# Moving the LayerNorm root ahead of the gather of the old state on GpSimd's queue, in the edge stage of a GNN kernel

## The chip, the cores and the metric

The kernel runs on one core of one Trainium2 chip. The metric is device time in microseconds. The kernel before was timed three times: 3722.71, 3725.80 and 3727.59 us, median 3725.8 us. Every row shown below comes from one profiled execution of it, and its times count from the start of that execution's span.

## The reference

One layer of a graph attention network with pre-normalisation. `x` has 100000 rows of 256, there are 25000 edges `src[e] -> dst[e]`, sorted by `dst`, and every node has an edge to itself besides (8 heads of 32 values):

```
h   = relu(layernorm(x))
xp  = h @ W                                   # 8 heads x 32
e   = leaky_relu(a_src(xp)[src] + a_dst(xp)[dst], 0.2)
alpha = softmax of e over the edges that share dst
out = segment_sum(alpha * xp[src], dst) + bias + h
y   = relu(layernorm(out) * ln_g + ln_b) @ W1 + b1 -> relu -> @ W2 + b2
result = x + y
```

(The ReLU stands between the two products of the last network; the LayerNorm has an epsilon of 1e-5.) The edges are sparse: most nodes have none but their own.

## The kernel before, in words

The program has four stages, one behind the other. The first loads and folds weights and begins to fill a table in memory of 272 floats per node (256 of message, 8 of softmax weight, 8 of maximum). The second finds edges of one tile that share a destination and ends the fill. **The edge stage**, which the change touches, walks over the 25000 edges in 196 tiles of 128 (`C` = 196): it gathers the rows of `x` of both ends of each edge, normalises them, forms scores and messages, merges them with what the table already holds for that destination, and writes the merged rows back. The node stage then reads `x` and the table in 196 tiles of 512 nodes and runs the dense network on each.

The edge stage is a software pipeline written out by hand. Each engine runs `step` once per step s, and in it does its share of several tiles: `at(k)` is the tile with the number s - k. Four steps stand unrolled in a loop. Engines meet through semaphores alone, and each engine takes its instructions strictly in the order of the code.

What happens to one tile t, by step:

- step t, GpSimd: two indirect gathers `xg<-in_x` (line 444), which land in `xg`.
- step t + 1, VectorE: statistics of both rows (lines 601 and 665), variance plus epsilon `ve` (line 685, counted by the semaphore `eps_added`); GpSimd: the root `rstd = ve ** -0.5` (line 474, semaphore `rooted`).
- step t + 2, VectorE: `nmr` (line 593, its first instruction of the step, waits for `rooted`); ScalarE: the normalised rows `hg`; GpSimd: their difference `hdif` (line 468).
- steps t + 3 and t + 4, TensorE: transposes `pT` of `hdif` and `hg`, products `pD`, and the spread `pG` of the scores; VectorE: the reduction of `pG` (line 688, the last instruction of its step).
- step t + 5, GpSimd: an indirect gather `old<-table` of the state that the table holds for the tile's destinations (line 455); VectorE and ScalarE: scores and weighing.
- step t + 6, TensorE: `pF`, what the tile before hands on; VectorE: the merge. It begins with line 611, `cur<-old,dv,pF`, which waits for the landing of `old` and for `pF`, and its last instruction is line 679, `new`, directly ahead of line 685 in the step.
- step t + 7, GpSimd: an indirect store `table<-new` (line 438).

GpSimd's order within a step s is: store of tile s - 7, two gathers of tile s, gather of the old state of tile s - 5, copy of the next indices (`taken`, line 425), `hdif` of tile s - 2, root of tile s - 1. The gather of the old state waits on the store of two tiles before it (`stored`), since both go to the same table.

VectorE's order within a step s: `nmr` of tile s - 2, lines 597, 601 and 604, the merge of tile s - 6 from line 611 on mixed with other tiles' work, line 679, line 685 (`ve` of tile s - 1), line 688.

Of the kernel before, what the change touches and what calls it, by code (L numbers as in the profile page):

```python
# [10 lines left out]
ALU = mybir.AluOpType  # L11
# [24 lines left out]
def pipeline(eng, step, tiles, depth, unroll):  # L36

    first = -(-(depth + unroll) // unroll) * unroll  # L40
    last = (tiles - 1) // unroll * unroll

    def fixed(s):
        step(lambda lag: Place(s - lag, s - lag + 16 * unroll, 0 <= s - lag < tiles, False))

    for s in range(first):
        fixed(s)
    with eng.Fori(0, (last - first) // unroll) as turn:
        i = turn * unroll + first
        for u in range(unroll):  # L50
            step(lambda lag, u=u: Place(i + (u - lag), u - lag + 16 * unroll, True, True))
    for s in range(last, tiles + depth):
        fixed(s)


def gat_kernel(nc, x, src, dst, w, att_src, att_dst, bias, ln_g, ln_b, w1, b1, w2, b2, out):
# [24 lines left out]
    with ExitStack() as whole:  # L81
        def sem(name, stack=whole):
            return stack.enter_context(nc.semaphore(name))

        def sb(name, shape, dt=F32, stack=whole):
            return stack.enter_context(nc.sbuf_tensor(name, shape, dt))
# [6 lines left out]
        def own_wait(eng):  # L93


            eng.sem_inc(passed[eng])
# [3 lines left out]
        half = sb("half", [P, 8])  # L100
# [27 lines left out]
        with ExitStack() as st:  # L128
# [28 lines left out]
            @block.sync  # L157
            def _(sp):
                by_row = "(c p) n -> p c n"
                sp.dma_start(biasb[:], bias.rearrange("(a n) -> a n", a=1).broadcast_to([P, D])).then_inc(loaded, 16)  # L160
                sp.dma_start(wf[:], w.rearrange(by_row, p=P)).then_inc(loaded, 16)
                sp.dma_start(w1f[:], w1.rearrange(by_row, p=P)).then_inc(loaded, 16)
                sp.dma_start(w2f[:], w2.rearrange(by_row, p=P)).then_inc(loaded, 16)
                for k, a in enumerate((att_src, att_dst)):
                    sp.dma_start(att[:, k], a.rearrange("(a h) d -> a (h d)", a=1).broadcast_to([P, D])).then_inc(loaded, 16)
                sp.dma_start(b2b[:], b2.rearrange("(a n) -> a n", a=1).broadcast_to([P, D])).then_inc(loaded, 16)
                for col, v in ((gcol, ln_g), (lbcol, ln_b), (b1col, b1)):
                    for c in range(KC):
                        if col is not gcol or c >= 0:
                            sp.dma_start(col[:, c:c + 1], v[c * P:(c + 1) * P].rearrange("(p a) -> p a", a=1)).then_inc(loaded, 16)  # L170

                sp.wait_ge(padded, 2)
                for tile, v in ((s_in, src), (d_index, dst)):
                    sp.dma_start(tile[0:FULL, :], v[0:FULL * C].rearrange("(p t) -> p t", t=C)).then_inc(indexed, 16)
                    sp.dma_start(tile[FULL:P, 0:REST], v[FULL * C:E].rearrange("(p t) -> p t", p=1)).then_inc(indexed, 16)
                sp.wait_ge(fill_ready, 1)
                fill_table(sp, 0, EARLY)
# [160 lines left out]
        with ExitStack() as st:  # L338
# [4 lines left out]
            ve = sb("ve", [P, 2, 2], F32, st)  # L343
            rstd = sb("rstd", [P, 2, 2], F32, st)
# [38 lines left out]
            eps_added = sem("eps_added", st)  # L383
            rooted = sem("rooted", st)
            shift_ready = sem("shift_ready", st)
            h_made = sem("h_made", st)
# [35 lines left out]
            @block.gpsimd  # L422
            def _(pool):
                def take(s):
                    pool.tensor_copy(taken[:, s.slot(4)], index[:, bass.ds(s.n, 1)].rearrange("p a b -> p (a b)")).then_inc(idx_ready, 1)

                take(Place(0, 0, True, False))

                def step(at):
                    ahead, g, m, h, r, e = at(-1), at(0), at(1), at(2), at(READS), at(7)  # L430
                    if e.live:
                        k = e.slot(2)

                        pool.wait_ge(merge, MERGE * (e.n + 1))
                        if e.after(1):
                            pool.wait_ge(stored, 16 * e.n)
                        own_wait(pool)
                        pool.indirect_dma_start(table, bass.IndirectOffsetOnAxis(taken[:, (e.slot_of + READS) % 4, 3:4], 0), new[:, k], None).then_inc(stored, 16)  # L438
                    if g.live:
                        k = g.slot(4)  # L440
                        pool.wait_ge(idx_ready, g.n + 1)
                        own_wait(pool)
                        for j in range(2):
                            pool.indirect_dma_start(xg[:, k, j], None, x, bass.IndirectOffsetOnAxis(taken[:, k, j:j + 1], 0)).then_inc(x_landed[k], 16)  # L444
                    if r.live:
                        k = r.slot(2)
                        if r.after(2):

                            pool.wait_ge(stored, 16 * (r.n - 1))
                            pool.wait_ge(merge, MERGE * (r.n - 2) + 1)  # L450
                        else:
                            pool.wait_ge(filled, 16 * NB)
                        pool.wait_ge(idx_ready, r.n + READS + 1)
                        own_wait(pool)
                        pool.indirect_dma_start(old[:, k], None, table, bass.IndirectOffsetOnAxis(taken[:, (r.slot_of + READS) % 4, 2:3], 0)).then_inc(old_landed[k], 16)
                    if ahead.looped or ahead.n < C + READS:
                        if ahead.after(4):


                            pool.wait_ge(h_made, 2 * (ahead.n - 3 if ahead.looped else min(ahead.n - 3, C)))  # L460
                            own_wait(pool)
                        take(ahead)
                    if h.live:
                        k = h.slot(2)
                        pool.wait_ge(h_made, 2 * (h.n + 1))
                        if h.after(2):
                            pool.wait_ge(h_turned, h.n - 1)
                        pool.tensor_tensor(hdif[:, k], hg[:, k, 0], hg[:, k, 1], ALU.subtract).then_inc(dif_made, 1)
                    if m.live:
                        k = m.slot(2)  # L470
                        pool.wait_ge(eps_added, m.n + 1)
                        if m.after(2):
                            pool.wait_ge(h_made, 2 * (m.n - 1))
                        pool.tensor_tensor(rstd[:, k], ve[:, k], half[:, 0:2], ALU.pow).then_inc(rooted, 1)
                pipeline(pool, step, C, DEPTH, 4)
                pool.wait_ge(stored, 16 * C)

# [555 lines left out]
```

## Time and profile before

| what | us |
|---|---|
| median of three runs | 3725.8 |
| span of the profiled execution | 3726.1 |
| TensorE busy in the span | 3389.5 (91%) |
| VectorE busy | 3222.7 (86%) |
| ScalarE busy | 2078.2 (56%) |
| GpSimd busy | 2718.8 (73%) |

The profiled execution has its span as its time; it lies 0.3 us from the median of the three runs, so the two are taken as one here. In the rows PE is TensorE, PEld its weight loads, DVE VectorE, ACT ScalarE, POOL GpSimd and SP SyncE. A transfer that GpSimd issues is held by GpSimd for as long as the row says (about 1 us); the data land later. `[2.61 <-X]` at the end of a row says that the engine stood idle for 2.61 us before it, and what ended that by the profile. The chain of waits that ended last lies wholly in the node stage and says nothing on the edge stage; that one is read from its own rows. The edge stage runs from about 237 us to about 1680 us of the span.

### The profile page before, as it was taken

How to read it: one execution, taken by the hardware profiler on the slowest of the kernel's cores; microseconds unless marked ns; L12 is line 12 of the kernel's file. 1: busy time of each engine (PE TensorE's matmuls, PEld its weight loads, DVE VectorE, ACT ScalarE, POOL GpSimd, SP SyncE). 2: the span in 40 equal slices, each digit the busy share in tenths (PEclk: the TensorE clock that was granted, in tenths of full speed). 3: DMA queues.
4: the chain of work that ended last, by engine and by line, in shares of the span. 5: the costliest groups of instructions: out<-in, count | busy, mean ns of one | idle time of the engine just before them, and what ended most of it. 6: DMA issues, size and time to landing. Idle time of an engine off the chain costs nothing.

```text
span 3726.1 us, 90780 instructions
## 1 busy us (share of the span) xinstructions
PE 3389.5 (91%) x23526; PEld 2985.9 (80%) x23526; DVE 3222.7 (86%) x11799; ACT 2078.2 (56%) x4904; POOL 2718.8 (73%) x3353
## 2 busy tenths in 40 slices
PE   3449998999998999986999999999999999999999
PEld 1127777777777777766999999999999999999998
DVE  7968999999999999986888888888888888888886
ACT  0003333333333333335777777777777777777776
POOL 0017787878787878765777777777777777777776
PEclk9999999999999999997999999999999999999999
DMA  9992222222222222223555545555554545555553
GB/s 377 427 402 74 75 77 75 77 74 77 74 77 75 76 75 77 75 65 121 154 154 157 154 152 152 152 156 154 155 157 154 153 152 152 153 156 153 157 158 108
DMA packets 207185, 525.57 MB, mean 141 GB/s; under 512 B 23718, under 2 KB 125604, under 8 KB 200868
## 3 DMA queue, kind: packets, MB, share of 16 engines
q1 hardware_dynamic: 169508, 419.02, 34.0%
q0 software_dynamic: 37632, 106.02, 9.6%
q8 instruction: 20, 0.33, 0.0%
q14 instruction: 25, 0.20, 0.0%
HBM read 285.71 MB, written 239.24 MB: 141 GB/s over the span
## 4 chain that ended last, share of the span: by engine, by line
PE 54%; DVE 0%; ACT 0%; DMA 0%; POOL 0%; issue 0%; POOLq 0%; DVEq 0%
PE p L994 15%; PE p L973 15%; PE p L1006 15%; PE pt L984 5%; PE pt L963 5%; DVE cT L800 0%; DMA xs<-in_x 0%; DVE sta L843 0%; DVE nT L821 0%; DVE r L839 0%; ACT cen L944 0%; DVE sta L808 0%; POOL uT L891 0%; POOLq L696 0%; ACT nT L929 0%
## 5 line engine op out<-in xcount | busy, mean ns | idle before, releaser
L896 POOL TENSOR_TENSOR xb<-xs,b2b 128x1024 f32<-128x1024 f32 x196 | 474.0, 2418 | 266.7 <-DVE y L829 266.7
L994 PE MATMUL p<-wi,cT 128*128 128x256 f32 x4704 | 607.4, 285 | 4.5 <-DVE cT L800 4.5
L973 PE MATMUL p<-w2p,uT 128*128 128x256 f32 x4704 | 605.2, 285 | 1.1 <-POOL uT L891 1.1
L489 ACT ACTIVATE hg<-xg,nmr,rstd 128x256 f32<-128x256 f32 x392 | 214.0, 593 | 678.2 <-DVE nmr L593 665.8
L1006 PE MATMUL p<-nT,w1p 128*128 128x512 f32 x2352 | 580.9, 395 | 3.1 <-DVE nT L821 3.1
L994 PEld LDWEIGHTS p<-wi,cT 128*128 128x128 f32 x4704 | 573.6, 190 | 5.2 <-DVE cT L800 5.2
L973 PEld LDWEIGHTS p<-w2p,uT 128*128 128x128 f32 x4704 | 569.4, 189 | 1.5 <-POOL uT L891 1.3
L554 PE MATMUL pG<-ident,raw 128*128 128x128 f32 x3136 | 553.7, 306 | 0.0
L891 POOL TENSOR_TENSOR uT<-up,uT 128x512 fp32r<-128x512 f32 x392 | 497.5, 1292 | 15.5 <-ACT uT L921 12.2
L1006 PEld LDWEIGHTS p<-nT,w1p 128*128 128x128 f32 x2352 | 426.2, 187 | 93.3 <-DVE nT L821 3.6
L554 PEld LDWEIGHTS pG<-ident,raw 128*128 128x128 f32 x3136 | 482.8, 194 | 18.8
L444 POOL DMA_INDIRECT xg<-in_x,taken x392 | 379.9, 969 | 122.1 <-issue 63.0
L910 ACT ACTIVATE cT<-pt 128x512 fp32r<-128x512 f32 x392 | 213.3, 595 | 372.6 <-PE pt L963 372.6
L553 PE MATMUL pG<-apart,identb 128*128 128x128 bf16 x1568 | 346.8, 221 | 68.8 <-DVE raw L688 68.8
L936 ACT ACTIVATE rn<-r,nmn,rsn 128x256 f32<-128x256 f32 x784 | 406.0, 598 | 3.5 <-POOL nmn L884 3.5
L800 DVE TENSOR_TENSOR cT<-pt,cT 128x512 fp32r<-128x512 f32 x392 | 252.5, 686 | 122.0 <-ACT cT L910 122.0
L821 DVE TENSOR_TENSOR nT<-pt,nT 128x512 fp32r<-128x512 f32 x392 | 252.6, 686 | 119.7 <-ACT nT L929 119.6
L944 ACT ACTIVATE cen<-xs,nm 128x256 f32<-128x256 f32 x784 | 333.8, 502 | 20.5 <-POOL nm L870 20.5
L839 DVE SCALAR_TENSOR_TENSOR r<-p,rsn,msg 128x256 f32<-128x256 f32 x784 | 323.6, 474 | 6.9 <-PE p L994 6.8
L808 DVE BATCH_NORM_STATS2 sta<-xs 128x6 f32<-128x256 f32 x784 | 273.5, 411 | 14.1 <-DMA xs<-in_x 14.1
L843 DVE BATCH_NORM_STATS2 sta<-r 128x6 f32<-128x256 f32 x784 | 273.1, 409 | 0.0
L438 POOL DMA_INDIRECT table<-new,taken x196 | 210.1, 1072 | 78.4 <-issue 54.4
(140 smaller groups left out, 7155.2 us busy)
## 6 DMA issues: line engine op xcount, KB each, us to landing
table<-fill SPq DMA_DIRECT2D x49, 2176.0 KB, 52.6
xs<-in_x SPq DMA_DIRECT2D x196, 512.0 KB, 3.4
msg<-table SPq DMA_DIRECT2D x196, 512.0 KB, 6.4
out<-y SPq DMA_DIRECT2D x196, 512.0 KB, 6.8
xg<-in_x,taken POOLq DMA_INDIRECT x392, 2.8
old<-table,taken POOLq DMA_INDIRECT x196
table<-new,taken POOLq DMA_INDIRECT x196, 2.6
wf<-in_L_gnn_W SPq DMA_DIRECT2D x1, 256.0 KB, 4.2
```

Of the source, the lines that this page charges most:

```text
L444: pool.indirect_dma_start(xg[:, k, j], None, x, bass.IndirectOffsetOnAxis(taken[:, k, j:j + 1], 0)).then_inc(x_landed[k], 16)
L553: nc.tensor.matmul(pG[:, h], identb[:], apart[:, k], start=True, stop=False)
L554: ins = nc.tensor.matmul(pG[:, h], raw[:, k, 2, h:h + 1].broadcast_to([P, P]), ident[:], start=False, stop=True)
L808: ins = nc.vector.bn_stats(sta[:, j, 0, q], xs[:, k, q])
L839: nc.vector.scalar_tensor_tensor(r[:, j, q], p1[:, q // 2, (q % 2) * D:(q % 2 + 1) * D], rsn[:, j, 0, q:q + 1], msg[:, j, q], ALU.mult, AL ...
L891: pool.tensor_tensor(uT[1][:, j, c], up[:, j, c], uT[0][:, j, c].bitcast(F32), ALU.subtract).then_inc(uT_low, 1)
L896: pool.tensor_tensor(xb[:, k], xs[:, k], b2b[:].rearrange("p (a n) -> p a n", a=1).broadcast_to([P, Q, D]), ALU.add).then_inc(xb_made, 1)
L936: ins = nc.scalar.activation(rn[:, j, q], r[:, j, q], ACT.Identity, bias=nmn[:, j, q:q + 1], scale=rsn[:, j, 1, q:q + 1])
L944: ins = nc.scalar.activation(cen[:, j, q], xs[:, k, q], ACT.Relu, bias=nm1[:, j, q:q + 1])
L973: ins = nc.tensor.matmul(p3[:, q // 2, (q % 2) * D:(q % 2 + 1) * D], uT[d][:, j, c, q * P:(q + 1) * P], w2p[e][:, c], start=(n == 0 and c ...
L994: ins = nc.tensor.matmul(p1[:, q // 2, (q % 2) * D:(q % 2 + 1) * D], cT[d][:, j, c, q * P:(q + 1) * P], wi[e][:, c], start=(n == 0 and c = ...
L1006: ins = nc.tensor.matmul(p2[:, o_], w1p[e][:, c, o_ * P:(o_ + 1) * P], nT[d][:, j, c], start=(n == 0 and c == 0), stop=(n == 2 and c == KC ...
```

## The change

The root of tile s - 1 moves from the end of GpSimd's step to a place between the two gathers of tile s and the gather of the old state of tile s - 5. Its waits (`eps_added` and `h_made`) go with it. Nothing else is changed, on any engine.

```
                         for j in range(2):
                             pool.indirect_dma_start(xg[:, k, j], None, x, bass.IndirectOffsetOnAxis(taken[:, k, j:j + 1], 0)).then_inc(x_landed[k], 16)
+                    if m.live:
+                        k = m.slot(2)
+                        pool.wait_ge(eps_added, m.n + 1)
+                        if m.after(2):
+                            pool.wait_ge(h_made, 2 * (m.n - 1))
+                        pool.tensor_tensor(rstd[:, k], ve[:, k], half[:, 0:2], ALU.pow).then_inc(rooted, 1)
                     if r.live:
                         k = r.slot(2)
...
                         pool.tensor_tensor(hdif[:, k], hg[:, k, 0], hg[:, k, 1], ALU.subtract).then_inc(dif_made, 1)
-                    if m.live:
-                        k = m.slot(2)
-                        pool.wait_ge(eps_added, m.n + 1)
-                        if m.after(2):
-                            pool.wait_ge(h_made, 2 * (m.n - 1))
-                        pool.tensor_tensor(rstd[:, k], ve[:, k], half[:, 0:2], ALU.pow).then_inc(rooted, 1)
```

GpSimd's queue in one step of the loop, before: `xg` are the gathered rows of `x`, `old` is the gathered state, `rstd` is the root, and in brackets stand the semaphores that a row waits for.

```order
L438 DMA table<-new,taken 100352x272 [waits merge,stored]
L441 REGISTER_ALU
L444 DMA xg<-in_x,taken 128x256 [waits idx_ready]
L444 DMA xg<-in_x,taken 128x256
L449 REGISTER_ALU
L450 REGISTER_ALU [waits stored]
L455 DMA old<-table,taken 128x272 [waits merge,idx_ready]
L425 ISA [waits h_made]
L425 COPY taken<-index 128x4
L465 REGISTER_ALU
L468 TENSOR_TENSOR hdif<-hg 128x256 [waits h_turned,h_made]
L474 TENSOR_TENSOR rstd<-ve,half 128x2 [waits h_made,eps_added]
```

The wait for `eps_added` stands last in the step, with nothing behind it but the next step's store. In the changed kernel, in the same step of GpSimd's queue (the lines behind the new place are numbered six higher):

```order
L438 DMA table<-new,taken 100352x272 [waits merge,stored]
L441 REGISTER_ALU
L444 DMA xg<-in_x,taken 128x256 [waits idx_ready]
L444 DMA xg<-in_x,taken 128x256
L450 TENSOR_TENSOR rstd<-ve,half 128x2 [waits h_made,eps_added]
L455 REGISTER_ALU
L456 REGISTER_ALU [waits stored]
L461 DMA old<-table,taken 128x272 [waits merge,idx_ready]
L425 ISA [waits h_made]
L425 COPY taken<-index 128x4
L471 REGISTER_ALU
L474 TENSOR_TENSOR hdif<-hg 128x256 [waits h_turned,h_made]
```

The root and its wait for `eps_added` now stand ahead of the gather of `old`, of the copy of the indices and of `hdif`; which tiles each instruction works on has not changed.

## Rows read from the trace of the kernel before

**Rows 1.** Busy time by stretch, edge stage; columns as in the header.
```profile
core 0: us, PE busy (x) PEld busy (x) DVE busy (x) ACT busy (x) POOL busy (x), PEclk, DMA share, GB/s
237.20:1680.50 1443.30, 1283.72 (x8426) 1054.65 (x8426) 1307.89 (x5488) 520.19 (x1764) 1123.92 (x1377) 0.98 0.27 83
```
**Rows 2.** Timeline, VectorE, one usual step: start us, us, engine line operation.
```profile
1028.11 0.49 DVE L611 SCALAR_TENSOR_TENSOR cur<-old,dv,pF 128x272 f32<-128x272 f32 x1
...
1031.90 0.95 DVE L679 TENSOR_TENSOR new<-kept,added 128x256 f32<-128x256 f32 x1
1032.78 0.68 DVE L685 TENSOR_SCALAR ve<-mv 128x2 f32<-128x2 f32 x1
...
1034.51 0.16 DVE L593 SCALAR_TENSOR_TENSOR nmr<-mv,rstd 128x2 f32<-128x2 f32 x1
...
1035.14 0.49 DVE L611 SCALAR_TENSOR_TENSOR cur<-old,dv,pF 128x272 f32<-128x272 f32 x1
```
**Rows 3.** Timeline, GpSimd, the same step.
```profile
1031.37 0.95 POOL L455 DMA_INDIRECT old<-table,taken  x1 [0.30 <-issue]
1032.31 0.21 POOL L425 COPY taken<-index 128x4 int32 x1
1032.47 0.96 POOL L468 TENSOR_TENSOR hdif<-hg 128x256 f32<-128x256 f32 x1
1033.54 0.74 POOL L474 TENSOR_TENSOR rstd<-ve,half 128x2 f32<-128x2 f32 x1
```
**Rows 4.** Timeline, VectorE, a step in which GpSimd was late.
```profile
997.65 0.49 DVE L611 SCALAR_TENSOR_TENSOR cur<-old,dv,pF 128x272 f32<-128x272 f32 x1
...
1001.44 0.39 DVE L679 TENSOR_TENSOR new<-kept,added 128x256 f32<-128x256 f32 x1
1001.75 0.16 DVE L685 TENSOR_SCALAR ve<-mv 128x2 f32<-128x2 f32 x1
```
**Rows 5.** Timeline, VectorE and GpSimd, the first merge and the step after it.
```profile
285.88 1.04 POOL L444 DMA_INDIRECT xg<-in_x,taken  x1 [0.19 <-issue]
...
286.32 0.29 DVE L613 COPY cur<-old 128x272 f32<-128x272 f32 x1
287.22 0.95 POOL L444 DMA_INDIRECT xg<-in_x,taken  x1 [0.31 <-ACT hg L489]
...
290.76 0.16 DVE L685 TENSOR_SCALAR ve<-mv 128x2 f32<-128x2 f32 x1
291.00 0.72 POOL L474 TENSOR_TENSOR rstd<-ve,half 128x2 f32<-128x2 f32 x1 [0.45 <-DVE ve L685]
291.93 1.08 POOL L438 DMA_INDIRECT table<-new,taken  x1 [0.20 <-issue]
```
**Rows 6.** Timeline, GpSimd and VectorE, near the end of the stage.
```profile
1650.21 0.49 DVE L611 SCALAR_TENSOR_TENSOR cur<-old,dv,pF 128x272 f32<-128x272 f32 x1
...
1664.72 0.96 POOL L455 DMA_INDIRECT old<-table,taken  x1 [2.61 <-DVE scale L662]
...
1667.56 0.50 DVE L611 SCALAR_TENSOR_TENSOR cur<-old,dv,pF 128x272 f32<-128x272 f32 x1 [0.42 <-DMA old<-table,taken]
```
**Rows 7.** Answer on line 444, 500 to 1500 us: issue to landing.
```profile
DMA to landing us min/median/max: 2.6/2.8/2.9
```
**Rows 8.** Timeline, GpSimd, two stores of neighbouring steps.
```profile
999.41 1.07 POOL L438 DMA_INDIRECT table<-new,taken  x1 [2.63 <-DVE part L639]
...
1006.19 1.07 POOL L438 DMA_INDIRECT table<-new,taken  x1 [0.20 <-issue]
```
**Rows 9.** Waits, 400 to 1600 us: who, for whom, total us, times, longest.
```profile
POOL table L438 <- DVE part L639: 10.5, 4, 2.6
...
POOL table L438 <- DVE before L649: 6.1, 2, 3.1
```
**Rows 10.** Timeline, TensorE, behind a late `hdif`.
```profile
1005.35 0.47 PE L542 MATMUL pT<-ident,hdif 128*128 128x128 f32 x1 [2.31 <-POOL hdif L468]
```
**Rows 11.** Busy time by stretch, behind the row above; columns as in rows 1.
```profile
1005.31:1008.73 3.42, 3.38 (x16) 3.13 (x17) 2.58 (x16) 2.21 (x7) 2.73 (x3) 0.50 0.17 64
```

## The prediction, made before the changed kernel had run

> **What bounds the kernel now.** The chain of waits ends in the node stage, which the change does not touch, so I went to the edge stage by itself. First the busy time by stretch: VectorE works 1307.89 of the 1443.30 us, 91%, TensorE 89%, GpSimd 78% [rows 1]. No engine is far from full, so a step is set either by VectorE's own work or by a loop of waits between VectorE and GpSimd. The length of a step comes from line 611, the start of the merge: the first merge stands at 286.32 (written there as line 613, a copy) [rows 5], that of tile 191 at 1650.21 [rows 6], so 1363.89 us for 191 steps, 7.14 us each; the usual step shown has 7.03 [rows 2]. Then one usual step on VectorE and GpSimd side by side, where the reader is to see two things.
>
> First, GpSimd already waits for `ve` in the usual step: `hdif` ends at 1033.43, `ve` at 1033.46, and the root begins at 1033.54, 0.08 us behind `ve` [rows 2, 3]. So the root cannot run earlier in time than it does, wherever it stands in the step; what the move changes is which of GpSimd's other work stands behind that wait.
>
> Second, `hdif` meets VectorE at the end of its step: line 679 takes 0.95 us and line 685 takes 0.68 there, against 0.39 and 0.16 in a step in which GpSimd was late and had no compute instruction beside them [rows 2, 4]. From line 611 to the end of `ve` that makes 5.35 us in the one (1028.11 to 1033.46) and 4.26 in the other (997.65 to 1001.91).
>
> **The change, part by part.** Nothing is added or removed; the root costs its 0.72 to 0.74 us of GpSimd before and after [rows 3, 5]. Moved behind the wait for `eps_added` are the gather of the old state, the copy of the indices, and `hdif`.
>
> *The gather of the old state.* Before, it is issued at 1031.37, which is 2.09 us ahead of the end of `ve`, and line 611 of the next step starts 3.77 us after its issue, at 1035.14 [rows 2, 3]. Afterwards it can only be issued when `ve` is done, the wait has ended and the root has run. The pieces:
>
> - end of `ve` to start of the root, with GpSimd waiting: 0.08 (290.92 to 291.00) [rows 5];
> - start of the root to the issue of the transfer behind it: 0.93 (291.00 to 291.93) [rows 5];
> - issue of the gather of `old` to the start of line 611 that waits for just that landing: 2.84 (1664.72 to 1667.56) [rows 6]. That gather was held for 0.96 us; a gather that follows a root is held 1.04, one that follows a transfer 0.95 [rows 5], so I add 0.09: 2.93;
> - line 611 to the end of `ve` in the same step, which issues the next turn: 4.26, without the collision [rows 4].
>
> Sum 8.20 us, and it is a closed loop of one step: `ve`, root, gather, landing, merge, `ve`. It is longer than the 7.14 of now, so it becomes the step. The same from the other side: the gather comes 2.09 + 1.01 = 3.10 later against `ve`, it had 3.77 - 2.93 = 0.84 in hand, so line 611 is 2.26 late; 5.35 - 4.26 = 1.09 comes back from the collision; 7.03 + 2.26 - 1.09 = 8.20.
>
> The landing of this gather is not listed by itself. Bounds: the gathers of `x` on the same queue land after 2.6 to 2.9 us [rows 7], which makes the step 7.87 at the low end, +139 us in the stage; the value taken is the one row that shows VectorE waiting for it. The Trainium skill, "DMA: Bandwidth & Descriptors", section "Anatomy of one DMA — SWDGE (gpsimd) path", gives a fit of about 2.0 us plus the bytes at 436 GB/s for a transfer that GpSimd issues; for 128 rows of 1088 bytes that is an estimate of 2.3 us, a step of 7.6 and some +86 us. The row with 2.84 is nearer to what happens here, since it ends where line 611 starts.
>
> *`hdif` and the copy.* The copy begins 0.94 and `hdif` 1.10 us after the gather's issue [rows 3], so `hdif` runs from 2.1 to about 3.0 us behind the end of `ve`. VectorE's `nmr` comes 1.05 behind `ve` and line 611 could come at 1.68 [rows 2] but now waits until 3.94. So `hdif` falls into a stretch where VectorE waits anyway, and the collision with lines 679 and 685 is gone; I cost its new place at nothing. Were the 1.09 us to stay, in this place or another, the step would be 9.29 and the time 410 us longer: that is the upper bound.
>
> `hdif` ends some 3 us later against `ve`, and TensorE's transposes of the next step follow it. From there to `pF` TensorE has at most a full step of work, 0.89 x 7.14 = 6.35 us [rows 1], so `pF` is ready about 9.4 us behind that `ve`, while the line 611 that needs it comes at 8.20 + 3.94 = 12.1. Cover 2.8 us.
>
> *The gathers of `x`.* A step of GpSimd without waiting takes 6.78 us (999.41 to 1006.19) [rows 8]. The second gather, the last thing ahead of the root, is issued at the latest 0.08 + 6.78 - 0.95 = 5.9 us behind `ve` and lands at 8.8; the statistics that need it follow `nmr` at 8.20 + 1.05 = 9.25. Covered, by 0.4 us.
>
> *Long waits ahead of the store.* In the stage GpSimd six times loses 2.6 to 3.1 us ahead of a store, about every 25th step [rows 8, 9]. In a step of 8.20 GpSimd has 8.20 - 6.78 = 1.4 us to spare, so about 1 us of each remains: 6 us.
>
> Sum: 191 x 8.20 - 1363.9 = 202, plus 6, to the span of 3726.1: **3934 us**. The span lies 0.3 us from the median of the runs.
>
> **Rivals.**
>
> *Faster, because VectorE is freed.* The 1.09 us per step of the collision go, and if the landing did not become the wait, the step would fall to GpSimd's 6.78: 191 x 0.36 = 69 us less, 3657. For it: lines 679 and 685 really are stretched by 0.56 and 0.52. By the Trainium skill, "SBUF — State Buffer", section "Who interferes with whom", a VectorE instruction with two inputs from SBUF and a GpSimd instruction that reads SBUF shut each other out, which is what `new` and `hdif` do; the rule speaks for this rival, since `hdif` leaves that place. Against it: it needs a landing within 7.14 - 0.08 - 0.93 - 4.26 = 1.87 us of the issue, and the shortest seen is 2.6 [rows 7].
>
> *The landing is shorter than 2.84.* Between 1.9 and 2.6 us of landing the step is 7.2 to 7.9, +10 to +140 us, 3740 to 3870. For it: the gather now has the queue to itself for longer. Against it: so it had in the row that gave 2.84, with 2.61 us of idle GpSimd ahead of it [rows 6].
>
> *More than the loop.* Steps of 8.4 to 9.3, 3970 to 4140: `hdif` finds VectorE elsewhere, or TensorE's clock falls. With 8.20 us for 6.35 of work TensorE idles 1.85 a step; behind an idle time of 2.31 its granted clock stood at 0.50, 1.2 GHz, for 3.42 us [rows 10, 11]. One such stretch a step costs at most 1.7 us of TensorE's work, 8.06 in all, still under 8.20; only two or more in most steps would show.
>
> *The move does nothing*, because GpSimd comes to the root after `ve` is done anyway. Then the gather would stay where it is, 3726. Against it: the 0.08 us of [rows 2, 3], and GpSimd's 6.78 of work in a step of 7.14.
>
> **Chances.** The loop with 8.05 to 8.4 per step, 3900 to 3976: 0.81. Shorter landing 0.06, more than the loop 0.08, faster 0.03, nothing 0.02. The range of 3890 to 3980 holds the first and the nearest parts of its neighbours. About 0.2% is what a measurement of this kernel can tell from no change: faster 0.03, within it 0.02, slower 0.95.
>
> **What would show it.** Right: line 611 is preceded in nearly every step by some 2.2 us of idle VectorE, ended by the landing of `old`, some 420 us in all; line 679 back at 0.39 and line 685 at 0.16; the root preceded by about 1.4 us of waiting for `ve`; a distance of line 611 to line 611 near 8.2. Wrong: VectorE idle ahead of line 593 or 688 instead, or line 611 to line 611 at 7 or less, or a distance from the gather's issue to line 611 far from 2.9.

## The result, and the profile after

The changed kernel takes 3936.5 us (median of four runs, 3935.28 to 3939.88) against 3726.7 us of the kernel before in the same comparison: a ratio of 1.0567, 95% interval 1.0552 to 1.0582. The forecast was 3934 us, range 3890 to 3980. The profiled execution of the changed kernel has a span of 3933.6 us, 207.5 more than the 3726.1 of before.

The step of the edge stage, read as in [rows 5, 6] from line 611 (the first merge is line 613): tile 0 and tile 191 on VectorE of the changed kernel. The bracket says how long VectorE stood idle, and for what.

```profile
286.06 0.30 DVE L613 COPY cur<-old 128x272 f32<-128x272 f32 x1 [3.84 <-DMA old<-table,taken]
...
1862.36 0.50 DVE L611 SCALAR_TENSOR_TENSOR cur<-old,dv,pF 128x272 f32<-128x272 f32 x1 [1.59 <-DMA old<-table,taken]
```

That is (1862.36 - 286.06) / 191 = 8.25 us a step, where it was 7.14. One turn of the loop, timeline of VectorE and GpSimd of the changed kernel (the rows that answer to [rows 2 to 4]; the root is line 450, the gather of `old` line 461, `hdif` line 474):

```profile
1000.86 1.01 POOL L461 DMA_INDIRECT old<-table,taken  x1 [0.23 <-issue]
...
1001.33 0.79 DVE L604 SCALAR_TENSOR_TENSOR cur<-rawsum 128x24 f32<-128x24 f32 x1
1001.88 0.20 POOL L425 COPY taken<-index 128x4 int32 x1
1002.03 0.72 POOL L474 TENSOR_TENSOR hdif<-hg 128x256 f32<-128x256 f32 x1
...
1003.72 0.50 DVE L611 SCALAR_TENSOR_TENSOR cur<-old,dv,pF 128x272 f32<-128x272 f32 x1 [1.60 <-DMA old<-table,taken]
...
1007.55 0.39 DVE L679 TENSOR_TENSOR new<-kept,added 128x256 f32<-128x256 f32 x1
1007.86 0.16 DVE L685 TENSOR_SCALAR ve<-mv 128x2 f32<-128x2 f32 x1
...
1008.10 0.73 POOL L450 TENSOR_TENSOR rstd<-ve,half 128x2 f32<-128x2 f32 x1 [1.60 <-DVE ve L685]
1009.04 1.01 POOL L461 DMA_INDIRECT old<-table,taken  x1 [0.22 <-issue]
...
1011.90 0.50 DVE L611 SCALAR_TENSOR_TENSOR cur<-old,dv,pF 128x272 f32<-128x272 f32 x1 [1.61 <-DMA old<-table,taken]
```

The reader is to follow the chain round: line 611 at 1003.72, `ve` done at 1008.02, root at 1008.10, gather at 1009.04, line 611 at 1011.90. VectorE stands idle ahead of line 611 for the landing, GpSimd ahead of the root for `ve`, and lines 679 and 685 are back at 0.39 and 0.16. The waits view says the same of the whole stage, first VectorE, then GpSimd (who, for whom, total us, times, longest):

```profile
DVE cur L611 <- DMA old<-table,taken: 313.8, 192, 2.0
```

```profile
POOL rstd L450 <- DVE ve L685: 329.7, 189, 7.7
```

Before, VectorE had no wait for `old` between the first merge and that of tile 191, and GpSimd's wait for `ve` was short in total:

```profile
POOL rstd L474 <- DVE ve L685: 14.4, 6, 7.4
```

In the changed kernel the landing of the gather is listed by itself too (answer on line 461, 500 to 1500 us), 2.8 to 3.2 us from its issue:

```profile
DMA to landing us min/median/max: 2.8/2.9/3.2
```

### The profile page after: what moved, and what is told of

Read it like the earlier page. It is cut to its first block, busy times and chain, and to the rows that moved or that the text cites. A ratio compares the mean times of both kernels' runs of the same rounds, so it can differ in the third digit from the quotient of the medians.

```text
span 3933.6 us, 90735 instructions
## 1 busy us (share of the span) xinstructions
PE 3468.8 (88%) x23526; PEld 3084.7 (78%) x23526; DVE 3186.2 (81%) x11799; ACT 2072.7 (53%) x4904; POOL 2689.9 (68%) x3353
## 4 chain that ended last, share of the span: by engine, by line
PE 51%; ACT 0%; DVE 0%; POOL 0%; DMA 0%; issue 0%; POOLq 0%; ACTq 0%; DVEq 0%
PE p L973 14%; PE p L994 14%; PE p L1006 14%; PE pt L963 4%; PE pt L984 4%; ACT cen L944 0%; DMA xs<-in_x 0%; DVE cT L800 0%; DVE nT L821 0%; POOL rsn L866 0%; ACT cT L910 0%; ACT rn L936 0%; DVE sta L808 0%; POOL uT L891 0%; POOLq L696 0%
## 5 line engine op out<-in xcount | busy, mean ns | idle before, releaser
L554 PE MATMUL pG<-ident,raw 128*128 128x128 f32 x3136 | 667.2, 346 | 0.0
L554 PEld LDWEIGHTS pG<-ident,raw 128*128 128x128 f32 x3136 | 575.1, 229 | 38.9
L553 PE MATMUL pG<-apart,identb 128*128 128x128 bf16 x1568 | 382.4, 244 | 0.0
L450 POOL TENSOR_TENSOR rstd<-ve,half 128x2 f32<-128x2 f32 x196 | 143.1, 730 | 330.2 <-DVE ve L685 329.7
L611 DVE SCALAR_TENSOR_TENSOR cur<-old,dv,pF 128x272 f32<-128x272 f32 x195 | 97.0, 497 | 314.1 <-DMA old<-table,taken 313.8
L518 ACT ACTIVATE raw<-pD 128x8 f32<-128x8 f32 x196 | 34.7, 177 | 550.6 <-PE pD L567 550.6
```

Source lines behind the costliest of these rows:

```text
L553: nc.tensor.matmul(pG[:, h], identb[:], apart[:, k], start=True, stop=False)
L554: ins = nc.tensor.matmul(pG[:, h], raw[:, k, 2, h:h + 1].broadcast_to([P, P]), ident[:], start=False, stop=True)
```

## The experiments

**The theory**: one closed loop of one step, `ve`, root, gather of `old`, landing, line 611, `ve`, sets the step. **Rival 1**: the loss comes from `hdif`, which also moved behind the wait, and from TensorE behind it. **Rival 2**: whatever stands behind the root's wait costs. **Rival 3**: TensorE's clock, whose granted share fell from 0.98 in the edge stage before [rows 1] to 0.92, carries part of it. Where an experiment changes only the order of GpSimd's step, its diff shows the names of the pieces alone; the changed kernel has: store, gathers of x, root, gather of old, copy, hdif.

**The root behind the gather of old** (first experiment).

```
 store, gathers of x
-root, gather of old, copy, hdif
+gather of old, root, copy, hdif
```

> The root stands between the gather of the old state and the copy of the indices, so only the copy and hdif are behind the wait for ve; the gather of old is ahead of it, as before the change. Theory (the loop ve, root, gather of old, landing, merge makes the step): that loop is cut; hdif leaves the end of VectorE's step; a step is GpSimd's 6.78 us or little more, 6.8 to 6.95, so 3660 to 3695 us, faster than both kernels. Rival 1 (the loss comes from hdif, 3 us later against ve, and from TensorE behind it): hdif is still behind the wait, so most of the loss stays, 3880 to 3940. Rival 2 (any work behind the root's wait costs, as GpSimd idles at it): between, 3780 to 3850.

Measured: 3648.3 us, 0.9789 of the kernel before (95% interval 0.9773 to 0.9806); 6.75 us a step from tile 0 to tile 191. The first two rows below give that step; the other three show that the gather (here line 455) is issued ahead of the root (line 461), and that line 611 follows it without waiting:

```profile
286.00 0.32 DVE L613 COPY cur<-old 128x272 f32<-128x272 f32 x1
...
1574.42 0.49 DVE L611 SCALAR_TENSOR_TENSOR cur<-old,dv,pF 128x272 f32<-128x272 f32 x1
```

```profile
1005.40 0.95 POOL L455 DMA_INDIRECT old<-table,taken  x1 [0.30 <-issue]
1006.38 0.74 POOL L461 TENSOR_TENSOR rstd<-ve,half 128x2 f32<-128x2 f32 x1
...
1008.41 0.49 DVE L611 SCALAR_TENSOR_TENSOR cur<-old,dv,pF 128x272 f32<-128x272 f32 x1
```

`hdif` still stands behind the wait for `ve`, and the whole loss is gone with a gain on top of it, so rivals 1 and 2 fall. It came out 12 us below the range that the theory gave.

**The root ahead of hdif alone** (second experiment).

```
 store, gathers of x
-root, gather of old, copy, hdif
+gather of old, copy, root, hdif
```

> The root stands between the copy of the indices and hdif, so hdif alone is moved behind the wait for ve. Theory: the loop through the landing is cut and the collision of hdif with the last two instructions of VectorE's merge is gone; hdif now meets the first instructions of VectorE's next step, nmr among them, and gives part of it back: 6.8 to 7.0 us a step, 3660 to 3700 us. Rival 1 (late hdif is the cause): 3880 to 3940.

Measured: 3643.9 us, 0.9779 (0.9763 to 0.9796), 6.72 us a step (286.23 to 1570.23), the best of all and below the theory's range by 16 us. GpSimd's timeline of this kernel shows what sets the step: in the steps shown, GpSimd's rows follow each other with gaps of about 0.3 us at most.

```profile
999.85 1.07 POOL L438 DMA_INDIRECT table<-new,taken  x1 [0.18 <-issue]
...
1004.88 0.73 POOL L468 TENSOR_TENSOR rstd<-ve,half 128x2 f32<-128x2 f32 x1
1005.60 0.71 POOL L474 TENSOR_TENSOR hdif<-hg 128x256 f32<-128x256 f32 x1
1006.49 1.07 POOL L438 DMA_INDIRECT table<-new,taken  x1 [0.18 <-issue]
...
1013.10 1.07 POOL L438 DMA_INDIRECT table<-new,taken  x1 [0.18 <-issue]
```

A store comes 6.64 and then 6.61 us after the one before: GpSimd is full, and its step is shorter than the 6.78 of [rows 8] that the expectation took as the floor. The mean of 6.72 is longer than these two, mainly because six stores come after a pause of 1.7 to 2.1 us. VectorE's side of it, groups of instructions of 290 to 1560 us of this kernel (busy us, mean ns of one | idle before):

```profile
L593 DVE SCALAR_TENSOR_TENSOR nmr<-mv,rstd 128x2 f32<-128x2 f32 x189 | 111.6, 590 | 47.7 <-POOL rstd L468 47.2
L679 DVE TENSOR_TENSOR new<-kept,added 128x256 f32<-128x256 f32 x189 | 74.2, 393 | 0.0
L685 DVE TENSOR_SCALAR ve<-mv 128x2 f32<-128x2 f32 x189 | 31.3, 166 | 0.0
```

`nmr`, which took 0.15 before, now takes 0.59 beside `hdif`, and lines 679 and 685 are back at 0.39 and 0.17. The collision has moved to a place where VectorE has time to lose: it waits for the root there, 47 us in 189 steps.

**Only the gather of old behind the root** (third experiment).

```
 store, gathers of x
-root, gather of old, copy, hdif
+copy, hdif, root, gather of old
```

> The copy and hdif stand ahead of the root, as before the change; the gather of old alone is behind it. Theory: the loop through the landing is whole, 8.2 us a step, and hdif now runs while VectorE is in the midst of its merge, which may add up to 0.7 us: 8.2 to 8.9 a step, 3930 to 4065 us. Rival 1 (late hdif is the cause): hdif is no longer late, 3710 to 3740.

Measured: 4102.7 us in a single run, 9.12 us a step (286.08 to 2027.73), 38 us above the theory's range. `hdif` is early again and the loss is larger than with the change itself: the sharpest contradiction of rival 1. The excess over the changed kernel's 8.25 is nearly all the collision, whose place the expectation had right and whose price, up to 0.7 us, it had too low: line 611 to the end of `ve` takes 0.82 us more than in the changed kernel in the mean of the steps. VectorE and GpSimd in one step of this kernel (here the gather is line 474, `hdif` line 457, the root line 463):

```profile
1007.71 0.50 DVE L611 SCALAR_TENSOR_TENSOR cur<-old,dv,pF 128x272 f32<-128x272 f32 x1 [2.14 <-DMA old<-table,taken]
...
1009.21 0.76 DVE L637 SCALAR_TENSOR_TENSOR part<-cur,fade 128x8 f32<-128x8 f32 x1
...
1010.29 0.33 DVE L649 TENSOR_TENSOR before<-part 128x8 f32<-128x8 f32 x1
...
1012.72 0.16 DVE L685 TENSOR_SCALAR ve<-mv 128x2 f32<-128x2 f32 x1
```

```profile
1009.71 0.19 POOL L425 COPY taken<-index 128x4 int32 x1
1009.87 0.73 POOL L457 TENSOR_TENSOR hdif<-hg 128x256 f32<-128x256 f32 x1
1012.96 0.72 POOL L463 TENSOR_TENSOR rstd<-ve,half 128x2 f32<-128x2 f32 x1 [2.37 <-DVE ve L685]
1014.01 1.04 POOL L474 DMA_INDIRECT old<-table,taken  x1 [0.33 <-issue]
```

Lines 637 and 649 (0.16 and 0.15 us undisturbed) take 0.76 and 0.33 beside the copy and `hdif`, so line 611 to the end of `ve` takes 5.17 us in this step, on the loop, where nothing hides it.

**The changed kernel without the wait for the landing** (fourth experiment).

```
-                        dve.wait_ge(old_landed[kc], 8 * (c.n - kc) + 16)
...
-                            nc.vector.scalar_tensor_tensor(row[:, 0:NR], old[:, kc], dv[:, c.slot(4), 2:3], pF[:, 0:NR], ALU.mult, ALU.add).then_inc(merge, 1)
+                            nc.vector.scalar_tensor_tensor(row[:, 0:NR], stale[:], dv[:, c.slot(4), 2:3], pF[:, 0:NR], ALU.mult, ALU.add).then_inc(merge, 1)
...
+                            pool.wait_ge(old_landed[k], 8 * (r.n - k))
```

The last line stands on GpSimd, the others on VectorE.

> The changed kernel, but line 611 and line 613 read a tile of zeros in place of the gathered old state and do not wait for its landing (the merge leaves out the state that the table held); the gather itself is still issued at its place and GpSimd waits for the landing of the gather two tiles before. Theory: the wait for the landing is the step; without it the step is set by GpSimd (6.78) or by VectorE with hdif beside its first instructions (about 6.8), 6.8 to 7.0 us, 3660 to 3700 us. Rival 1 (late hdif): no change, 3925 to 3945. Rival 3 (TensorE's lower clock): most of the loss stays.

Measured: 3686.2 us in a single run, 6.95 us a step (281.43 to 1608.12), inside the theory's range. GpSimd's instructions stand in the order of the changed kernel, with one wait more; VectorE's wait for the landing makes the 250 us. What is late next shows in VectorE's waits of this kernel, 290 to 1560 us (line 606 here is line 601 elsewhere):

```profile
DVE stats L606 <- DMA xg<-in_x,taken: 71.7, 169, 1.0
```

The gathers of `x` land 0.4 us too late in 169 of some 183 steps: they come after `hdif` in GpSimd's queue, and `hdif` now comes after the wait. In the changed kernel the longer step covers that.

**A second root ahead of the gather, and behind it** (fifth and sixth experiment). Both add one root of `ones` into a tile that nothing reads.

```
-root, gather of old, copy, hdif
+root, second root, gather of old, copy, hdif          (fifth)
+root, gather of old, second root, copy, hdif          (sixth)
```

> The changed kernel with a second root of 0.73 us, into a tile that nothing reads, directly behind the root and so ahead of the gather of old. Theory: it lies on the one-step loop and lengthens each step by its whole 0.73 us: 191 x 0.73 = 139 us more than the changed kernel, 4065 to 4085 us. Rival 1 (the loss runs through hdif and TensorE, a loop over two steps): half of it, 0.36 a step, about 4005 us. Rival 3 (TensorE's clock is the cause): GpSimd's extra work is absorbed, 3935 to 3960.

> The same second root, behind the gather of old and so ahead of the copy of the indices and of hdif. Theory: it is off the loop, GpSimd has 1.6 us of waiting in each step to give and hdif still ends before line 611 starts: 3930 to 3950 us. Rival 1 (late hdif): 0.36 to 0.73 us more a step, 4005 to 4075.

Measured: ahead 4058.5 us, 1.0894 (1.0875 to 1.0912), 122 us more than the changed kernel; behind 3951.6 us, 1.0606 (1.0588 to 1.0623), 15 us more. The same instruction costs eight times as much on the one side of the gather as on the other, which the loop through the gather gives and no rival does. GpSimd in the fifth kernel (root line 452, second root line 456, gather line 467):

```profile
1008.42 0.72 POOL L452 TENSOR_TENSOR rstd<-ve,half 128x2 f32<-128x2 f32 x1 [1.59 <-DVE ve L691]
1009.14 0.69 POOL L456 TENSOR_TENSOR rstd_again<-ones,half 128x2 f32<-128x2 f32 x1
1010.01 1.01 POOL L467 DMA_INDIRECT old<-table,taken  x1 [0.18 <-issue]
```

From root to gather it takes 1.59 us here and 0.94 in the changed kernel: 0.65 more, not the 0.73 that was expected, since the second root takes 0.69 and the gather follows it by 0.18 where it follows the single root by 0.21. 191 x 0.65 = 124, near the 122 measured; the time lies 7 us below the expected range. Behind the gather the time lies 2 us over the theory's range: 0.07 us a step more than the changed kernel, lost between line 611 and `ve` (median 4.38 against 4.30). The copy into `dv` is the row that grew most there, 0.27 us on average against 0.16; what slows it stays open.

**TensorE kept busy** (seventh experiment).

```
-                        pe.wait_ge(dif_made, a.n + 1)
                         if a.after(1):
                             pe.wait_ge(hT_ready, a.n)
+                        for _ in range(6):
+                            nc.tensor.transpose(pT[:, 3], ident[:], ident[:])
+                        pe.wait_ge(dif_made, a.n + 1)
```

> The changed kernel with six more 128x128 transposes of the identity a step on TensorE, in the time in which it waits for hdif (they write a part of pT that the real transposes write afterwards). Theory: TensorE's stretches at 1.2 GHz, 63 of them between 290 and 1560 us in the changed kernel, grow fewer or stay, and the time stays within 10 us of the changed kernel's 3936. Rival 3 (the lower clock carries part of the loss): the time falls by 20 us or more if the stretches go.

Measured: 3937.8 us, 1.0567 (1.0550 to 1.0585), the changed kernel's own ratio. Busy time by stretch, 290 to 1560 us, first of the changed kernel, then of this one (us, engine by engine, then the granted clock, the DMA share and GB/s):

```profile
290.00:1560.00 1270.00, 1072.16 (x6619) 908.84 (x6617) 996.54 (x4306) 404.99 (x1386) 859.80 (x1078) 0.92 0.22 66
```

```profile
290.00:1560.00 1270.00, 1070.99 (x7550) 929.09 (x7549) 997.38 (x4308) 409.01 (x1386) 860.01 (x1078) 1.00 0.22 66
```

The granted clock goes from 0.92 to 1.00, the stretches at 1.2 GHz that began in this time, 63 of them, are gone, and the time stays (3937.8 against 3936.5). So rival 3 falls: the lower clock is there, and costs nothing that can be measured.

## Why the prediction was right, point by point

- *The root cannot come earlier than `ve`; what matters is what stands behind it.* Right. In the usual step the root follows `ve` by 0.08 in both kernels, and the first two experiments move it without any other edit and change only which work follows it.
- *The loop of 8.20 us.* Term by term, forecast and one turn of the changed kernel: `ve` to root 0.08 and 0.08; root to gather 0.93 and 0.94; gather to line 611 2.93 and 2.86; line 611 to `ve` 4.26 and 4.30. Their sum in that turn is 8.18. Over all turns the means are 0.11, 0.94, 2.90 and 4.30, and the step is 8.25: the landing came out slightly shorter than forecast, and the other three terms slightly longer. The row near the end of the stage [rows 6] was the right one to take the landing from: it shows an engine waiting for just this transfer. The fit of the Trainium skill's page "DMA: Bandwidth & Descriptors" (section "Anatomy of one DMA — SWDGE (gpsimd) path"), an estimate of 2.3 us, lies below the smallest landing of 2.8 here; the measurement decides.
- *The collision at lines 679 and 685 goes, and `hdif` costs nothing in its new place.* Right, and seen: 0.39 and 0.16. But *"VectorE idle some 2.2 us ahead of line 611, some 420 us in all"* missed: it is 1.6 us and 313.8. The collision did not vanish, it went to line 604, which takes 0.79 in the turn shown (0.67 in the mean) where it took 0.17 before, inside the wait, and so counts as work and not as idleness. The sum is not touched by it.
- *Long waits ahead of the store, 6 us.* Too dear. The pauses are still there, ahead of the stores of the same six tiles in both kernels (49, 74, 99, 124, 149 and 174): 2.6 to 3.1 us before, 1.7 to 2.1 us in the changed kernel. But no step of the changed kernel is longer than 8.65 us, so the term is some 2 us: the pauses are shorter, and GpSimd had 1.6 us of waiting in each step to give and not 1.4, as its own work is 6.6 us and not 6.78. As they keep their places when the steps around them change, VectorE's lines 639 and 649, which [rows 9] names for them, are not shown to be their cause; what is, stays open.
- *The sum.* 191 x 8.253 - 1363.9 = 212 us in the stage, pauses included, where 202 + 6 stood; what lies outside these 191 steps came out 4.9 us shorter, which no term foresaw. That the total is only 2.5 us off is in part luck: these errors cancel.
- *The rival "faster, because VectorE is freed"* fell for the reason it was given, the landing, and its price was nearly right: with the landing out of the loop and the collision gone from lines 679 and 685, the second experiment gained 82 us where 69 were worked out from a GpSimd step of 6.78. The rule of the page "SBUF — State Buffer" of the Trainium skill (section "Who interferes with whom") on a VectorE instruction with two inputs from SBUF and a GpSimd instruction that reads SBUF agrees with lines 593, 604, 637, 649 and 679, which have both inputs there and are stretched beside `hdif`, and with lines 639 and 646, which have one input in PSUM and keep 0.15 and 0.40 us beside `hdif` in the third experiment. It is not the whole account: line 685, stretched from 0.16 to 0.68 beside `hdif` [rows 4, 2], reads one tensor alone.
- *The rival "more than the loop"* had one of its conditions, TensorE's clock falling, and not its price: the seventh experiment takes the falls away and the time stays.

## What to carry to other kernels

A wait that moves forward in an in-order queue puts everything behind it on the waited engine's path; ask first which transfer is then issued late, and add its issue, its landing and the work that follows it up to the same wait. If that closes a loop of one step, and its sum is longer than the step is now, the sum becomes the step, whatever the busy shares say. And a waiting instruction may be moved for the sake of what it passes: here the root belongs behind the gather and ahead of `hdif`, which makes the kernel 2.2% faster than before.

## What was not expected of the hardware

TensorE's granted clock fell far more often than in the kernel before, 63 times against 5 between 290 and 1560 us: idle for 0.2 to 2.2 us ahead of its transposes in nearly every step of 8.25 us, it was granted 0.92 on average, in short stretches at 1.2 GHz; with six transposes more in each step, 7550 matmul instructions against 6619 in that time, it was granted 1.00. The other is how much the place of one GpSimd subtraction of 0.72 us, with the copy of 0.2 us ahead of it, is worth: beside VectorE's work on the loop the step was 9.12 us, just ahead of VectorE's wait it was 8.25.
